# Softmax sums of an attention layer: half of them accumulated by the exponentials instead of by ones products

## Chip, cores and metric

One core of one Trainium2 chip. The metric is the device time of one execution, in microseconds (us); lower is better. The time before is the median of three runs.

## The reference, cut to what matters

A gated layer on x of 8 sequences (batches, B) of 128 tokens with 128 features: cross-attention with 16 heads of 8 features, then a mixture of experts (8 experts, 2 per token, and a shared one) behind two layer norms. The part that the change touches is the attention:

```
q = (layernorm(x) @ Wq.T) ; k = ctx @ Wk.T ; v = ctx @ Wv.T      # 16 heads of 8
scores = einsum('bhqd,bhkd->bhqk', q, k) * 8 ** -0.5
scores = where(causal, scores, -1e9)
attn = softmax(scores, axis=-1)          # exp(s - max) / sum over keys
x = x + tanh(g_xattn) * (einsum('bhqk,bhkd->bhqd', attn, v) @ Wo.T)
x = x + tanh(g_ffn) * moe(layernorm(x))
```

## The kernel before, in words

The program has three stages. Up to about 102 us it runs the attention of the eight batches; then comes a short serial stage that finishes the routing of tokens to experts, and from about 119 us on it works through 23 tiles of routed tokens and adds up the results.

**Units.** The 16 heads of a batch are handled in four units of four heads (SETS = ROWS = 4; unit w of a pair of batches is batch c = w // 4, set s = w % 4). For each unit:

- TensorE writes the mask (L789, a bf16 identity product of 512 columns) and the scores (L792, with 32 rows of q against the zero-padded keys kz) into one of four PSUM banks. These are issued for two units at a time (`scores`).
- VectorE takes the negated row maxima of the four heads (L566, `negmax`).
- ScalarE computes P = exp(score - max), four instructions of 128 x 128 (L452, `expo`).
- TensorE transposes P (L802, `weights_T`). For the sets in WARM_SETS, which is set 1, it first writes the mask product of 512 columns into the same bank (L800); the transposes overwrite it, and nothing reads it.
- ScalarE copies the transposed P out of PSUM (L459, `p_out`).
- TensorE multiplies it by two zero-padded operands (L814, `values`): four products with the values Vz into the columns 0 to 127 of the bank Ob, and four with Oz, which holds ones, into the columns 128 to 255. Over the four units these leave, for each head feature (partition) and query (column), the weighted sum of values and the softmax sum.

After the fourth unit VectorE takes the reciprocal of the sums (L572) and multiplies (L575, both in `weigh`) to get aT, which TensorE projects with Wo (L822, `out_proj`). An f32 product shows as two records each of LDWEIGHTS and MATMUL, a transpose as one of each.

**Order.** Each engine has one in-order stream, written out by hand in a function `pair` for each engine: for each unit a few fixed steps, with work of the neighbouring batches put between. For TensorE:

- s = 0: transposes of the unit before, scores of sets 2 and 3, `values` of the unit before that (set 2 of the batch before), queries of the next batch (L771), `rank`;
- s = 1: transposes of unit 0, `values` of set 3 of the batch before, transpose of the normalised x of two batches on (`x_T`, L766), value projection (L781), then the wait for VectorE's copy xT (L557) and `n_T` (L830), the transpose of the second norm's output of two batches back;
- s = 2: transposes of unit 1 (with L800), scores of sets 0 and 1 of the next batch, `values` of unit 0, `out_proj` (L822), `logits` (L834);
- s = 3: transposes of unit 2, `values` of unit 1, keys of two batches on (L776).

VectorE's stream has, at s = 0, `keys_out` (L551) and two maxima; at s = 1 `weigh`, `x_out` (L557) and `n_out` (L561); at s = 2 two maxima, then `top` (L595 to L599) and `route` (L604 to L609), the routing of the batch two back; at s = 3 `residual` (L581 to L589), which makes X2 and its variance. GpSimd waits for that variance (L362), computes the second norm (L369, L372, L374, `normed`), and then the first norm of a later batch (xn, L356, `normalise`), which `x_T` transposes. ScalarE's stream has `q_out` (L440) at s = 1, ahead of the exponentials of unit 1; then for each unit `expo` and the `p_out` of the unit before; `v_out` (L445) at s = 2.

All four exponentials' banks, P, PT, kz, qT and Vz have two or four buffers; Ob and aT have one.

Of the kernel before, what the change touches and what calls it, by code (L numbers as in the profile page):

```python
# [6 lines left out]
B, T, D = 8, 128, 128  # L7
H, HD = 16, 8
SETS, ROWS = 4, 4
# [9 lines left out]
VW = SETS * (T + HD)  # L19
EPS = 1e-5  # L20
GU, DN = 2 * F, FC * D
WARM_SETS = (1,)
SKIP = 4096
NW = D + 1
ROOM = B * T
# [10 lines left out]
def gated_layer(nc, x_h, ctxT_h, vec_h, wsmall_h, wgu_h, wdn_h, const_h, out_h):  # L36
    f32, f32r, bf16, i32, u32 = mybir.dt.float32, mybir.dt.float32r, mybir.dt.bfloat16, mybir.dt.int32, mybir.dt.uint32
    ALU, ACT, AX = mybir.AluOpType, mybir.ActivationFunctionType, mybir.AxisListType.X
    ctx = ExitStack()
    with ctx:  # L40
        def sb(name, shape, dt=f32):
            return ctx.enter_context(nc.sbuf_tensor(name, shape, dt))

        def sem(name):
            return ctx.enter_context(nc.semaphore(name))
# [12 lines left out]
        identb = sb("identb", [T, T], bf16)  # L58
        ltb = sb("ltb", [T, T], bf16)
        maskb = sb("maskb", [T, SETS, T], bf16)  # L60
# [14 lines left out]
        nm = sb("nm", [T, 4, SETS])  # L75
        P = sb("P", [T, 2, ROWS, T])
        PT = sb("PT", [T, 2, ROWS, T])
        rec = sb("rec", [D, T])
        aT = sb("aT", [D, T])
        wo = sb("wo", [D, D])  # L80
# [64 lines left out]
        def sems(name, n):  # L145
# [27 lines left out]
            sems(n, 4) for n in ("gat", "sca", "wgt", "pe_gT", "pe_g", "pe_gu",  # L173
                                 "pe_y", "a_gT", "a_s", "v_h", "a_y", "v_si"))
        p_go = sem("p_go")
        v_f1, v_out, st_o = sem("v_f1"), sem("v_out"), sem("st_o")

        block = ctx.enter_context(nc.Block())
# [8 lines left out]
        def unit_done(eng, list_, i, w):  # L187

            q, m = divmod(w, SETS)
            if not isinstance(i, int) or i + q >= 0:  # L190
                eng.wait_ge(list_[m], i + (q + 1))

        def seq_done(eng, s, i, c):

            if not isinstance(i, int) or i + c >= 0:
                eng.wait_ge(s, i + (c + 1))
# [11 lines left out]
        def has(i, c):  # L208

            return not isinstance(i, int) or 0 <= i + c < B  # L210
# [130 lines left out]
        def _(pool):  # L341
# [2 lines left out]
            pool.memset(fill[:, 0:D], 0.0).then_inc(p_fill, 1)  # L344
            pool.memset(fill[:, D:NW].bitcast(i32), SKIP).then_inc(p_fill, 1)
            pool.memset(Oz[:, :], 0.0).then_inc(p_set, 1)
            pool.wait_ge(p_set, 3)
            pool.memset(own(Oz[:, :]), 1.0).then_inc(p_set, 1)
            pool.wait_ge(v_ve1, 1)
            pool.tensor_tensor(r1[:, :], ve1[:, :], mhalf[:, :], ALU.pow).then_inc(p_r1, 1)  # L350
# [80 lines left out]
        def _(act):  # L431
# [16 lines left out]
            def expo(i, w):  # L448
                unit_done(act, v_max, i, w)
                unit_done(act, pe_T, i, w - 2)  # L450
                for j in range(ROWS):
                    last = act.activation(P[:, w % 2, j, :], Sb[w % 4][:, j * T:(j + 1) * T], ACT.Exp,  # L452
                                          bias=nm[:, w % 4, j:j + 1])
                last.then_inc(a_exp[w % 4], 1)

            def p_out(i, w):
# [20 lines left out]
            last = B - 2  # L477
# [40 lines left out]
        def _(dve):  # L518
# [50 lines left out]
            def weigh(i, c):  # L569
# [4 lines left out]
                seq_done(dve, pe_wo, i, c - 1)  # L574
                dve.tensor_tensor(aT[:, :], Ob[:, 0:T], rec[:, :], ALU.mult).then_inc(v_att, 1)  # L575

            def residual(i, c):

                b = i + c
                seq_done(dve, pe_wo, i, c)  # L580
                dve.scalar_tensor_tensor(X2[:, seq(b)], Mi[:, 0:D], tg[:, 0:1], X[:, seq(b)], ALU.mult,  # L581
                                         ALU.add).then_inc(v_x2, 1)
                seq_done(dve, v_x2, i, c)
                dve.bn_stats(st2[:, c % 2, :], X2[:, seq(b)]).then_inc(v_st2, 1)
                dve.wait_ge(v_st2, 2 * b + 1)
                seq_done(dve, p_n, i, c - 2)
                dve.bn_aggr(mv2[:, c % 2, :], st2[:, c % 2, :]).then_inc(v_st2, 1)
                dve.wait_ge(v_st2, 2 * b + 2)
                dve.tensor_scalar(ve2[:, c % 2:c % 2 + 1], mv2[:, c % 2, 1:2], 1.0 + EPS, EPS * EPS, ALU.mult,  # L589
                                  ALU.add).then_inc(v_ve2, 1)  # L590
# [10 lines left out]
            def route(b):  # L601

                routed(dve, b, IX)
                dve.tensor_tensor(M[:, b], iota8[:, :].unsqueeze(1).to_broadcast((T, 2, E)),  # L604
                                  ix8[:, b, 0:2].unsqueeze(2).to_broadcast((T, 2, E)), ALU.is_equal).then_inc(v_route, 1)
                routed(dve, b, OH)
                dve.tensor_tensor(Mb[:, b, :], M[:, b, 0, :], M[:, b, 1, :], ALU.add).then_inc(v_route, 1)
                routed(dve, b, MB)
                dve.tensor_tensor(cum[:, b + 1, :], cum[:, b, :], Mb[:, b, :], ALU.add).then_inc(v_route, 1)  # L609
# [34 lines left out]
            def pair(i):  # L644
                for w in range(8):
                    c, s = divmod(w, SETS)
                    if s == 0 and has(i, c + 1):
                        keys_out(i, c + 1)
                    if s == 0:
                        negmax(i, w + 2)  # L650
                        negmax(i, w + 3)
                    if s == 1 and has(i, c - 1):
                        weigh(i, c - 1)
                    if s == 0 and has(i, c - 3):
                        place(i + c - 3)
                    if s == 1 and has(i, c + 2):
                        x_out(i, c + 2)
                    if s == 1 and has(i, c - 2):
                        n_out(i, c - 2)
                    if s == 2 and has(i, c + 1):  # L660
                        negmax(i, w + 2)
                        negmax(i, w + 3)
                    if s == 2 and has(i, c - 2):
                        top(i + c - 2)
                        route(i + c - 2)
                    if s == 3 and has(i, c - 1):
                        residual(i, c - 1)
            for i in range(0, B, 2):
                pair(i)
            last = B - 2  # L670
# [87 lines left out]
        def _(pe):  # L758
# [36 lines left out]
            def weights_T(i, w):  # L795
                unit_done(pe, a_exp, i, w)
                unit_done(pe, a_PT, i, w - 1)
                if w % SETS in WARM_SETS:

                    pe.matmul(Tb[:, :], identb[:, :], maskb[:, :, :].rearrange("p s t -> p (s t)"), start=True, stop=True)  # L800
                for j in range(ROWS):
                    last = pe.transpose(Tb[:, j * T:(j + 1) * T], P[:, w % 2, j, :], ident)  # L802
                last.then_inc(pe_T[w % 4], 1)

            def values(i, w):
                c, s = divmod(w, SETS)

                if s == 0:
                    seq_done(pe, a_v, i, c)
                    seq_done(pe, v_att, i, c - 1)  # L810
                for o, wide in ((0, Vz[:, c % 2, :]), (T, Oz[:, :])):
                    for j in range(ROWS):
                        g = slice(32 * j, 32 * j + 32)
                        last = pe.matmul(Ob[g, o:o + T], wide[:, s * T + 32 * j:s * T + 32 * j + 32], PT[:, w % 2, j, :],  # L814
                                         start=(s == 0 and o == 0), stop=(s == SETS - 1 and o == T), skip_group_check=True)
                last.then_inc(pe_PV[w % 4], 1)

            def out_proj(i, c):
# [33 lines left out]
            seq_done(pe, v_kz, 0, 0)  # L852
            x_T(0, 0)
            queries(0, 0)
            pe.wait_ge(p_set, 4)
            pe.wait_ge(v_setup, 1 + 4)
            scores(0, 0, (0, 1))
            x_T(0, 1)
# [155 lines left out]
```

## Time and profile before

| | us |
|---|---|
| median of 3 runs | 194.03 |
| lowest, highest | 192.86, 194.91 |
| profiled execution, device time | 194.99 |
| its span, first to last instruction | 192.4 |
| TensorE busy in the span | 144.8 (75%) |
| VectorE, ScalarE, GpSimd busy | 88.1, 84.1, 69.9 |

The profiled execution's own time, 194.99 us, is 2.6 us above its span. Times in the rows count from the span's start. A row of a timeline merges instructions of one group that run one after the other: its length goes from the first start to the last end, and ends of matmuls are modelled, so that a group's rows overlap; what a group costs the stream is best read from its start to the next group's start. Some matmul records are missing.

### The profile page before, as it was taken

Reading aid. Unit: us, or ns where it says so; the run is one execution under the profiler, and the core shown is the slowest. Engines: PE = TensorE matmul, PEld = TensorE weight load, DVE = VectorE, ACT = ScalarE, POOL = GpSimd, SP = SyncE. Lnnn points to the kernel's source line nnn. Section 1 sums busy time; section 2 is a strip of 40 time slices with the busy share of each in tenths; the row PEclk is TensorE's granted clock in tenths of the full one; section 3 lists DMA queues with packets and bytes.
Section 4 is the critical chain, followed back from the end, with each engine's and each line's share of the span. In section 5 each row is a group of like instructions: output and inputs, shape, how many; then the busy total and the mean of one; then the engine's idle time right before and its main releaser. Section 6 shows DMA issues by size and latency. Waiting matters only on the chain.

```text
span 192.4 us, 4309 instructions
## 1 busy us (share of the span) xinstructions
PE 144.8 (75%) x1305; PEld 103.8 (54%) x1319; DVE 88.1 (46%) x300; ACT 84.1 (44%) x255; POOL 69.9 (36%) x89
## 2 busy tenths in 40 slices
PE   0239999897979798999976738898998989799000
PEld 0112546564645554565553217787998988698000
DVE  0623524554857768486764881122241322222335
ACT  2001466767476576567854012343434443243300
POOL 4171000060381818254548463142542542334300
PEclk9999999999999999999999786999999999999755
DMA  6674050406939198101000013678776767770073
GB/s 178 172 123 110 0 123 3 125 2 114 89 107 156 44 168 180 45 2 33 0 29 12 19 53 111 193 202 226 218 229 195 202 204 194 214 211 32 6 231 91
DMA packets 24435, 22.37 MB, mean 116 GB/s; under 512 B 1999, under 2 KB 20692, under 8 KB 24416
## 3 DMA queue, kind: packets, MB, share of 16 engines
q1 hardware_dynamic: 22480, 19.19, 43.5%
q0 software_dynamic: 1248, 2.11, 3.2%
q10 hardware_dynamic: 688, 0.83, 1.2%
q8 instruction: 10, 0.16, 0.4%
q14 instruction: 9, 0.07, 0.1%
HBM read 15.19 MB, written 7.38 MB: 117 GB/s over the span
## 4 chain that ended last, share of the span: by engine, by line
PE 41%; SPq 19%; issue 12%; DVE 10%; DMA 9%; POOL 4%; ACT 3%; POOLq 0%; DVEq 0%; ACTq 0%
PE bank L792 10%; PE bank L814 7%; PE bank L802 7%; SPq L313 5%; SPq L316 5%; SPq L307 5%; SPq L309 4%; PE bank L789 4%; PE bank L952 3%; DMA X<-in_x 3%; DMA YG<-y_d 3%; DVE rec L572 2%; PE bank L771 2%; PE bank L961 2%; DMA XG<-xg_d 2%
## 5 line engine op out<-in xcount | busy, mean ns | idle before, releaser
L452 ACT ACTIVATE P<-bank,nm 128x128 f32<-128x128 f32 x128 | 36.7, 387 | 4.5 <-DVE nm L566 4.5
L415 POOL DMA_INDIRECT y_d<-Y,sring x23 | 22.3, 970 | 36.7 <-issue 35.5
L952 PE MATMUL bank<-gT,WG 128*128 128x128 f32 x276 | 34.7, 276 | 0.0
L952 PEld LDWEIGHTS bank<-gT,WG 128*128 128x128 f32 x276 | 32.6, 192 | 0.2 <-issue 0.2
L566 DVE TENSOR_REDUCE nm<-bank 128x4 f32<-128x512 f32 x32 | 20.6, 686 | 21.7 <-PE bank L792 20.1
L730 DVE TENSOR_TENSOR gH<-gS,bank 128x384 f32<-128x384 f32 x23 | 12.7, 554 | 38.2 <-issue 16.4
L459 ACT ACTIVATE PT<-bank 128x512 f32<-128x512 f32 x32 | 19.5, 609 | 15.7 <-PE bank L802 15.6
L362 POOL TENSOR_TENSOR r<-ve,mhalf 128x1 f32<-128x1 f32 x8 | 4.6, 571 | 48.6 <-DVE ve L589 48.4
L802 PE MATMUL bank<-cst,P 128*128 128x128 f32 x128 | 20.6, 285 | 1.2 <-ACT PT L459 1.0
L792 PE MATMUL bank<-kz,qT 32*128 32x512 f32 x64 | 19.9, 702 | 0.0
L961 PE MATMUL bank<-WD,gH 128*128 x138 | 19.3, 276 | 0.1
L386 POOL DMA_INDIRECT xg_d<-nr,sloti x16 | 16.5, 1032 | 7.8 <-DVE sloti L619 4.3
L961 PEld LDWEIGHTS bank<-WD,gH 128*128 128x128 f32 x138 | 17.2, 192 | 0.3 <-issue 0.3
L802 PEld LDWEIGHTS bank<-cst,P 128*128 128x128 f32 x128 | 15.6, 150 | 2.5 <-issue 1.9
L508 ACT ACTIVATE Y<-bank 128x128 f32<-128x128 f32 x23 | 6.4, 277 | 19.8 <-PE bank L961 13.6
L504 ACT ACTIVATE gS<-bank 128x384 f32<-128x384 f32 x23 | 11.3, 490 | 8.6 <-PE bank L952 7.2
L814 PE MATMUL bank<-PT,Vz 128*32 128x128 f32 x256 | 13.6, 285 | 0.4 <-DVE aT L575 0.4
L814 PE MATMUL bank<-PT,Oz 128*32 128x128 f32 x256 | 12.9, 273 | 0.0
L814 PEld LDWEIGHTS bank<-PT,Vz 128*32 128x32 f32 x256 | 5.1, 107 | 14.1 <-issue 10.7
L932 PE MATMUL bank<-cst,XG 128*128 128x128 f32 x23 | 7.0, 306 | 6.5 <-DMA XG<-xg_d 5.5
L440 ACT ACTIVATE qT<-bank 128x128 f32<-128x128 f32 x8 | 2.2, 277 | 19.0 <-PE bank L771 19.0
L789 PE MATMUL bank<-maskb,identb 128*128 128x512 bf16 x22 | 8.7, 446 | 1.1 <-ACT qT L440 0.6
(119 smaller groups left out, 185.7 us busy)
## 6 DMA issues: line engine op xcount, KB each, us to landing
WG<-in_wgu SPq DMA_DIRECT2D x23, 384.0 KB
xg_d<-fill SPq DMA_DIRECT2D x8, 516.0 KB, 6.7
WD<-in_wdn SPq DMA_DIRECT2D x3, 512.0 KB, 8.4
XG<-xg_d SPq DMA_DIRECT2D x23, 64.5 KB
cT<-in_ctxT SPq DMA_DIRECT2D x8, 64.0 KB
X<-in_x SPq DMA_DIRECT2D x2, 256.0 KB, 5.1
YG<-y_d SPq DMA_DIRECT2D x2, 256.0 KB, 4.3
YG<-y_d ACTq DMA_DIRECT2D x2, 256.0 KB, 4.7
```

The lines of the kernel that those rows point to most:

```text
L386: pool.indirect_dma_start(xg_d, bass.IndirectOffsetOnAxis(sloti[:, b, k:k + 1], 0), nr[:, b, k, :], None, bounds_check=XROWS - 1, oob_is_e ...
L415: pool.indirect_dma_start(y_d, bass.IndirectOffsetOnAxis(sring[:, m % 4:m % 4 + 1], 0), Y[:, m % 4, :], None, bounds_check=PAIRS - 1, oob_ ...
L452: last = act.activation(P[:, w % 2, j, :], Sb[w % 4][:, j * T:(j + 1) * T], ACT.Exp, bias=nm[:, w % 4, j:j + 1])
L459: act.activation(PT[:, w % 2], Tb[:, :].rearrange("p (j t) -> p j t", j=ROWS), ACT.Copy)\
L566: dve.tensor_reduce(nm[:, w % 4, :], Sb[w % 4][:, :].rearrange("p (j t) -> p j t", j=ROWS), AX, ALU.max, negate=True).then_inc(v_max[w % 4 ...
L730: dve.tensor_tensor(gH[:, m % 2, :], gS[:, m % 2, :], TU[m % 2][:, 0:F], ALU.mult).then_inc(v_h[m % 4], 1)
L789: pe.matmul(Sb[g][:, :], identb[:, :], maskb[:, :, :].rearrange("p s t -> p (s t)"), start=True, stop=False)
L792: pe.matmul(Sb[g][:, :], qT[r, c % 2, :], kz[r, c % 2].rearrange("p j t -> p (j t)"), start=False, stop=True).then_inc(pe_S[g], 1)
L802: last = pe.transpose(Tb[:, j * T:(j + 1) * T], P[:, w % 2, j, :], ident)
L814: last = pe.matmul(Ob[g, o:o + T], wide[:, s * T + 32 * j:s * T + 32 * j + 32], PT[:, w % 2, j, :], start=(s == 0 and o == 0), stop=(s == ...
L952: last = pe.matmul(bk[:, f:f + T], WG[:, m % 4, o + f:o + f + T], gT[:, m % 2, :], start=True, stop=True)
L961: last = pe.matmul(TY[(m - 1) % 2][:, 0:D], gH[:, (m - 1) % 2, f * T:(f + 1) * T], WD[:, f, bass.ds(e, D)], start=(f == 0), stop=(f == FC ...
```

## The change

The constant WARM_SETS goes, and with it the product at L800; SUMMED = 2 comes. For the sets 0 and 1 of each batch the four exponentials also accumulate the sum of their row (`accum_out`) into a small tile `sums`, and the four products with Oz are left out. A new VectorE step, `sums_out`, copies these eight sums for each query, each repeated eight times, into a zeroed tile `rx` (128 x 64 of its 128 x 128 elements). One f32 product of rx with the identity, in `values` of set 2, adds them to the sums columns of Ob. For sets 2 and 3 the Oz products stay. GpSimd zeroes rx once at the start.

```diff
-WARM_SETS = (1,)
+SUMMED = 2
...
+        sums = sb("sums", [T, 2, SUMMED, ROWS])
+        rx = sb("rx", [T, D])
...
+            pool.memset(rx[:, :], 0.0).then_inc(p_set, 1)
+            pool.wait_ge(p_set, 4)
...
             def expo(i, w):
                 unit_done(act, v_max, i, w)
                 unit_done(act, pe_T, i, w - 2)
+                c, s = divmod(w, SETS)
+                if s == 0:
+                    seq_done(act, v_rx, i, c - 2)
                 for j in range(ROWS):
+                    if s < SUMMED:
+                        last = act.activation(P[:, w % 2, j, :], Sb[w % 4][:, j * T:(j + 1) * T], ACT.Exp,
+                                              bias=nm[:, w % 4, j:j + 1], accum_out=sums[:, c % 2, s, j:j + 1])
+                    else:
...
+            def sums_out(i, c):
+                unit_done(dve, a_exp, i, SETS * c + SUMMED - 1)
+                seq_done(dve, pe_rx, i, c - 1)
+                dve.tensor_copy(rx[:, :].rearrange("p (j s e) -> p s j e", j=ROWS, s=SETS)[:, 0:SUMMED],
+                                sums[:, c % 2].unsqueeze(3).to_broadcast((T, SUMMED, ROWS, HD))).then_inc(v_rx, 1)
...
                     if s == 2 and has(i, c - 2):
                         top(i + c - 2)
                         route(i + c - 2)
+                    if s == 2:
+                        sums_out(i, c)
                     if s == 3 and has(i, c - 1):
                         residual(i, c - 1)
...
             def weights_T(i, w):
                 unit_done(pe, a_exp, i, w)
                 unit_done(pe, a_PT, i, w - 1)
-                if w % SETS in WARM_SETS:
-                    pe.matmul(Tb[:, :], identb[:, :], maskb[:, :, :].rearrange("p s t -> p (s t)"), start=True, stop=True)
...
                 for o, wide in ((0, Vz[:, c % 2, :]), (T, Oz[:, :])):
+                    if o and s < SUMMED:
+                        continue
                     for j in range(ROWS):
...
+                if s == SUMMED:
+                    seq_done(pe, v_rx, i, c)
+                    pe.matmul(Ob[:, T:2 * T], rx[:, :], ident, start=False, stop=False, skip_group_check=True).then_inc(pe_rx, 1)
                 last.then_inc(pe_PV[w % 4], 1)
```

## Rows read from the trace of the kernel before

**Rows 1.** Chain that ended last, in order of time: start, length, what.

```profile
24.41 0.59 PE bank L800
...
64.91 0.97 DVE rec L572
...
75.60 0.97 DVE rec L572
```

**Rows 2.** Windows: start:end, length, busy PE, PEld, DVE, ACT, POOL, then PEclk, DMA, GB/s.

```profile
14.00:23.00 9.00, 8.34 (x21) 3.37 (x22) 3.75 (x10) 1.77 (x8) 0.79 (x1) 1.00 0.24 59
...
64.50:75.20 10.70, 9.55 (x116) 5.79 (x111) 7.32 (x24) 6.74 (x24) 5.42 (x8) 1.00 0.77 118
```

**Rows 3.** Timeline of a steady batch, TensorE: start, us, engine, line, operation, [idle before].

```profile
65.44 0.33 PE L766 MATMUL bank<-cst,xn 128*128 128x128 f32 x1 [0.60 <-POOL xn L356]
...
66.44 0.33 PE L830 MATMUL bank<-cst,nr 128*128 128x128 f32 x1 [0.44 <-DVE xT L557]
66.83 0.60 PE L802 MATMUL bank<-cst,P 128*128 128x128 f32 x4
...
67.79 1.13 PE L792 MATMUL bank<-kz,qT 32*128 32x512 f32 x4
68.84 0.42 PE L814 MATMUL bank<-PT,Vz 128*32 128x128 f32 x8
69.09 0.40 PE L814 MATMUL bank<-PT,Oz 128*32 128x128 f32 x8
69.42 0.49 PE L822 MATMUL bank<-wo,aT 128*128 128x128 f32 x2
69.74 0.29 PE L834 MATMUL bank<-wsm,NT 128*128 128x8 f32 x2
```

**Rows 4.** Timeline, VectorE and GpSimd: the same steady batch.

```profile
66.11 0.28 DVE L557 COPY xT<-bank 128x128 f32<-128x128 f32 x1
...
71.23 0.16 DVE L609 TENSOR_TENSOR cum<-cum,Mb 128x8 bf16<-128x8 bf16 x1
71.31 0.34 DVE L581 SCALAR_TENSOR_TENSOR X<-bank,tg,X 128x128 f32<-128x128 f32 x1
...
72.47 0.57 POOL L362 TENSOR_TENSOR r<-ve,mhalf 128x1 f32<-128x1 f32 x1 [4.54 <-DVE ve L589]
...
75.27 0.79 POOL L356 TENSOR_SCALAR xn<-X,mv,r 128x128 f32<-128x128 f32 x1
```

**Rows 5.** Timeline: two places elsewhere that price single instructions.

```profile
96.00 0.38 PE L800 MATMUL bank<-maskb,identb 128*128 128x512 bf16 x1
...
96.22 0.60 PE L802 MATMUL bank<-cst,P 128*128 128x128 f32 x4
...
111.67 0.23 DVE L694 TENSOR_TENSOR over<-tots,thr 128x64 f32<-128x64 f32 x1
```

**Rows 6.** ScalarE's smallest instruction, from the groups by shape.

```profile
L434 ACT ACTIVATE tg<-vec 128x2 f32<-128x2 f32 x1 | 0.2, 203 | 5.5 <-DMA vec<-in_vec 5.5
```

**Rows 7.** Timeline, ScalarE: the same steady batch.

```profile
74.47 0.28 ACT L440 ACTIVATE qT<-bank 128x128 f32<-128x128 f32 x1 [1.80 <-PE bank L771]
74.64 1.14 ACT L452 ACTIVATE P<-bank,nm 128x128 f32<-128x128 f32 x4
75.64 0.62 ACT L459 ACTIVATE PT<-bank 128x512 f32<-128x512 f32 x1
```

**Rows 8.** Waits, whole span: TensorE's L800 for ScalarE: us in total, times, longest.

```profile
PE bank L800 <- ACT PT L459: 1.3, 3, 0.5
```

**Rows 9.** Timeline of the first batches: the same TensorE work, slow and fast.

```profile
19.63 2.08 PE L792 MATMUL bank<-kz,qT 32*128 32x512 f32 x4
...
22.23 1.06 PE L802 MATMUL bank<-cst,P 128*128 128x128 f32 x4
...
26.63 1.13 PE L792 MATMUL bank<-kz,qT 32*128 32x512 f32 x4
```

**Rows 10.** The page, part 2: granted TensorE clock in 40 slices of the span, in tenths.

```profile
PEclk9999999999999999999999786999999999999755
```

More of the change, by code:

```diff
@@ L175, in gated_layer @@
         p_go = sem("p_go")
+        v_rx, pe_rx = sem("v_rx"), sem("pe_rx")
         v_f1, v_out, st_o = sem("v_f1"), sem("v_out"), sem("st_o")
@@ L346, in _ @@
             pool.memset(Oz[:, :], 0.0).then_inc(p_set, 1)
-            pool.wait_ge(p_set, 3)
+            pool.memset(rx[:, :], 0.0).then_inc(p_set, 1)
+            pool.wait_ge(p_set, 4)
             pool.memset(own(Oz[:, :]), 1.0).then_inc(p_set, 1)
@@ L450, in expo @@
                 unit_done(act, pe_T, i, w - 2)
+                c, s = divmod(w, SETS)
+                if s == 0:
+                    seq_done(act, v_rx, i, c - 2)
                 for j in range(ROWS):
-                    last = act.activation(P[:, w % 2, j, :], Sb[w % 4][:, j * T:(j + 1) * T], ACT.Exp,
-                                          bias=nm[:, w % 4, j:j + 1])
+                    if s < SUMMED:
+                        last = act.activation(P[:, w % 2, j, :], Sb[w % 4][:, j * T:(j + 1) * T], ACT.Exp,
+                                              bias=nm[:, w % 4, j:j + 1], accum_out=sums[:, c % 2, s, j:j + 1])
+                    else:
+                        last = act.activation(P[:, w % 2, j, :], Sb[w % 4][:, j * T:(j + 1) * T], ACT.Exp,
+                                              bias=nm[:, w % 4, j:j + 1])
                 last.then_inc(a_exp[w % 4], 1)
@@ L854, in _ @@
             queries(0, 0)
-            pe.wait_ge(p_set, 4)
+            pe.wait_ge(p_set, 5)
             pe.wait_ge(v_setup, 1 + 4)
```

## Prediction

> **What bounds the kernel now.** I read the chain that ended last first, then one steady batch of the timeline engine by engine, the windows, and the first batches for the clock. In the chain the reciprocal of a batch comes at 64.91 and again at 75.60 us: a batch takes 10.69 us, and from 43.5 to 86.3 us four such intervals follow each other [rows 1]. In a window of 10.70 us TensorE is busy 9.55 us, VectorE 7.32, ScalarE 6.74, GpSimd 5.42 [rows 2]. So the attention is a TensorE stage with one hole in each batch. The hole is at s = 1: x_T starts at 65.44 when GpSimd's xn is there, and n_T only at 66.44, after VectorE's copy xT of 66.11 to 66.39 [rows 3, 4]. That copy stands in VectorE's stream behind the reciprocal (64.91 to 65.88) and aT. Had the reciprocal come sooner, the copy would have waited for x_T alone, whose end is 65.77. There is about 0.30 us between this second chain and the first. From the stage's end the routing and the expert tiles hang on the last batch in a serial way, so what the attention gains or loses I carry to the end one to one.
>
> The second chain is closed in itself: n_T, transposes, masks, scores, maxima, routing (its last step cum at 71.23), residual (71.31), GpSimd from 72.47 to the end of xn at 76.06, x_T, xT, n_T [rows 3, 4]. Removing products that are not in it cannot shorten it.
>
> **The change part by part.** All durations are distances from start to start.
>
> - Oz products gone in two of four units. One such group runs from 69.09 to 69.42, the Vz group before it from 68.84 to 69.09 [rows 3]. What follows needs its 128-column weight load either way, so the shorter distance goes: 2 x 0.25 = 0.50 us a batch, all in TensorE's stream.
> - L800 gone: from 96.00 to 96.22, 0.22 us [rows 5]. It is in both chains.
> - The product with rx, f32, two records: like L822, 69.42 to 69.74, 0.32 us [rows 3]. The ends are 0.22 (the distance of L800) and 0.49 (L822's whole row); I take 0.32, the same shape. It sits ahead of the next batch's queries. Behind its wait for rx would stand queries, rank and the transposes of unit 3; but rx is written at about 71.4 us and used at about 73.9, so nothing waits.
> - TensorE's stream in a steady batch: -0.50 - 0.22 + 0.32 = -0.40 us, to 10.29.
> - `sums_out` on VectorE: 64 elements for each partition. The trace has a 128 x 64 operation of 0.23 us [rows 5]; two small steps next to each other are 0.08 us apart [rows 4]. I take 0.20, near the row of its size; it removes nothing there, so no gain is possible. It stands ahead of `residual`, in the second chain, behind exponentials that are long done. The second chain: 10.69 - 0.30 (the distance to the first) - 0.22 + 0.20 = 10.37 us. This is now the longer one. So a steady batch gains 0.32 us, and four intervals 1.28 us.
> - Accumulating on ScalarE: no row shows it. I expect one small instruction behind each exponential that writes the sum out, eight a batch. Lower end 0. The smallest instruction of this engine has 0.203 us [rows 6]; neighbours overlap by about 0.13 us, since four exponentials of 0.38 us each take 1.14 us (and qT, of 0.28 us, is 0.17 us ahead of the first) [rows 7]. With that overlap an addition costs 0.07, without it 0.20, and if also the next exponential's overlap is lost, 0.33; the far end is an exponential's own 0.39. I take 0.15, between the first two, 0.60 us for a unit.
> - What hides it: in the steady batch the copy PT of unit 0 (75.64 to 76.26) is done about 0.9 us before L800 of the next batch [rows 3, 7]. In the changed kernel queries, and with them qT, the exponentials of unit 1 and that copy, come 0.40 us sooner plus four additions: 75.98 us plus 4 additions for the transposes of unit 1, which would start at 66.62 + 10.37 = 76.99. The cover of 1.0 us holds up to 0.25 us each. Then ScalarE is the bound: a batch of 9.36 us plus four additions.
> - Where it is not hidden: L800 waited for ScalarE's PT three times, 1.3 us in all [rows 8]. These are the first two batches and the seventh, which has no xT to wait for. There 0.60 us goes onto the path, against 0.22 (the first batch, 0.43 at the half clock) and, for the other two, 0.18 more of products. First batch +0.17, second +0.20, seventh +0.20.
> - The eighth batch: -0.50 - 0.22 + 0.32 on TensorE, -0.40; a `sums_out` of 0.20 stands ahead of the seventh residual, which the closing stage waits for: -0.20 in all.
> - Zeroing rx on GpSimd and the new waits of ScalarE for v_rx of two batches back: nothing; GpSimd is idle before 9 us, and those values are a batch old.
>
> Sum: -1.28 + 0.17 + 0.20 + 0.20 - 0.20 = -0.91 us. Against the profiled execution of 194.99 that is 194.1; this execution was 0.96 us above the median of 194.03, so the forecast for a median is 193.1 us. The stage loses 3.2 us of TensorE work (0.40 in eight batches) and gains 0.9, because two other chains lie close behind.
>
> The Trainium skill (ScalarE: Activation LUTs, What ACT_TABLE_LOAD costs) says that an ACTIVATE with immediates takes 186 ns plus 0.833 ns an element and that neighbours overlap by about 93 ns. The overlap measured here is larger, 0.13 us (0.38 less a third of 1.14 - 0.38) [rows 7]. By that page an addition would be an estimated 0.09 us, and the sum -1.6 us instead of -0.9. Nothing of it enters the sum.
>
> **The rivals.**
>
> 1. *TensorE's clock comes later or falls: slower.* From 14 to 23 us TensorE is busy 8.34 of 9.00 us, and still runs at the lower of its two levels, 1.2 GHz, although the granted clock reads 1.00 there: four records of the scores take 2.08 us, at 26.63 they take 1.13 us [rows 2, 9]. The four transposes at 22.23 are slow too, and the speed comes only after L800 (24.41), the next transposes and two masks [rows 1, 9]. L800, a full product of 512 columns, stands in the stretch just ahead of the rise, and the change takes it and half of the ones products away. Where the clock would rise half a batch later, TensorE's work of that half (its stream without the hole, some 8.4 us a batch, hence 4.2) takes twice as long, less the 0.5 us of hole: +3.6 us, 196.7. The point from which it decides: an eighth of a batch at the lower level eats the whole gain (0.9 of some 7.4 us for a full one), and 0.4 of a batch makes it slower by over 1%. For it: the rows just named, and the low clock again in slices 23 to 25 and in the last three [rows 10]. Against it: in the attention the granted clock never drops through holes of 1 us, and half of Oz products is a small share. The Trainium skill (TensorE: Matmul & The Clock Gate, Part 4: PE-mode transpose) says that transposes do not count as activity for the clock. By this rule the stretches of transposes lose their one full product with L800, and this rival would be the likely case; the trace agrees so far as the clock was still low after the slow transposes at 22.23 [rows 9]. Chance 0.27.
> 2. *The additions are nearly free.* With 0 us each, the first batch gains 0.43, the second, seventh 0.40 each, the four steady ones 1.28, the last 0.20: -2.7 us, 191.3. For it: ScalarE is busy only 6.74 of 10.70 us [rows 2]. Against it: no instruction of this engine, however small, has less than 0.203 us [rows 6]. Chance 0.23.
> 3. *ScalarE becomes the bound.* With 0.33 to 0.39 us each a batch takes 10.68 to 10.92 us: 0 to +0.9 for four, +0.9 to +1.2 for each of three, -0.2: +2.5 to +4.2 us, 196.5 to 198.2. For it: an addition must wait for its exponential's end. Against it: the engine's rows all overlap [rows 7]. Chance 0.10.
>
> **How the numbers follow.** The forecast has the remaining 0.40. Its own spread (additions of 0.07 to 0.25, the rx product 0.22 to 0.49, `sums_out` 0.08 to 0.23) is 191.8 to 194.9. The range reaches to most of rivals 1 and 2: 190.6 to 197.0. A measurement of this kernel tells about 1% from no change, 192.1 to 196.0 us here. Faster by over 1%: nearly all of rival 2 and a third of the forecast, less what the clock takes, 0.33. Slower by over 1%: most of rivals 3 and 1 (0.25), and a little of the forecast, 0.27. Within 1%: 0.40.
>
> **What would show it.** In the changed profile: no L800; half as many Oz records; two records a batch of a product rx with the identity, 0.3 us apart from what follows; a new ScalarE instruction behind each of 64 exponentials, whose distance to the next tells the addition; a copy rx of about 0.2 us between cum and residual. The reciprocals of the steady batches should be 10.3 to 10.4 us apart, with x_T still waiting for xn and the copy xT now following x_T rather than aT. L802 of unit 1 should wait for PT in the first two batches and the seventh. The forecast is wrong if steady scores groups have 2.0 us instead of 1.1 anywhere in the attention, if the first fast group comes well after 27 us (rival 1), or if PT of unit 0 ends the wait of the transposes in steady batches too (rival 3).

## The result, and the profile after

The changed kernel takes 197.72 us in the median of 10 runs (195.51 to 198.81), the kernel before 195.0 us in 10 runs (192.86 to 197.99). The ratio is 1.0148, with a 95% interval of 1.0085 to 1.0211: slower by 1.5%. This ratio and those below leave out, for each kernel, the runs over 1.5% above its fastest; with all runs counted the medians give 1.014 here. The forecast was 193.1 us with a range of 190.6 to 197.0.

The profiled execution took 197.89 us. First its page, parts 1 and 2.

```profile
span 195.8 us, 4157 instructions
...
PE   0249899999898979798985756688999989899100
...
PEclk9999999999999999999999955899999999999855
```

The granted clock answers to [rows 10]: high through the attention, as far as this line tells. The timeline of TensorE in the first batches tells more (columns as in [rows 9]).

```profile
23.03 0.64 PE L801 MATMUL bank<-wsm,cT 128*128 128x128 f32 x2
24.52 1.09 PE L819 MATMUL bank<-cst,P 128*128 128x128 f32 x4 [0.85 <-ACT PT L470]
...
26.39 2.08 PE L812 MATMUL bank<-kz,qT 32*128 32x512 f32 x4
...
33.05 2.08 PE L812 MATMUL bank<-kz,qT 32*128 32x512 f32 x4
...
37.09 1.06 PE L819 MATMUL bank<-cst,P 128*128 128x128 f32 x4
38.08 0.43 PE L833 MATMUL bank<-PT,Vz 128*32 128x128 f32 x8
...
40.62 1.13 PE L812 MATMUL bank<-kz,qT 32*128 32x512 f32 x4
```

In the kernel before, the scores group at 26.63 us had 1.13 us [rows 9]. Here the groups at 26.39 and 33.05 us still have 2.08 us, the transposes at 37.09 are slow, and only from 38.08 us on are products fast: TensorE stays at the lower of its two levels for some 11 us longer. The first reciprocal of a batch stands at 38.79 us instead of 33.91: +4.9 us. From it to the last one are 66.91 us instead of 68.38: -1.5 us. Behind the last one both executions take 90.1 us. These three make the +3.4 us between the spans, 192.4 and 195.8 us.

The steady batches, in the chain that ended last, as in [rows 1]:

```profile
48.15 0.97 DVE rec L583
...
58.61 0.97 DVE rec L583
...
69.07 0.97 DVE rec L583
...
79.52 0.97 DVE rec L583
```

A steady batch takes 10.46 us instead of 10.69. TensorE in one of them, answering to [rows 3] (the rx product is L837, the transposes L819, `values` L833, keys L796):

```profile
69.73 0.33 PE L786 MATMUL bank<-cst,xn 128*128 128x128 f32 x1 [0.73 <-POOL xn L360]
...
70.61 0.33 PE L852 MATMUL bank<-cst,nr 128*128 128x128 f32 x1 [0.31 <-DVE xT L568]
70.77 0.60 PE L819 MATMUL bank<-cst,P 128*128 128x128 f32 x4
...
73.61 0.63 PE L819 MATMUL bank<-cst,P 128*128 128x128 f32 x4
74.18 0.43 PE L833 MATMUL bank<-PT,Vz 128*32 128x128 f32 x8
74.53 0.49 PE L796 MATMUL bank<-cT,wsm 128*128 128x128 f32 x2
75.03 0.63 PE L819 MATMUL bank<-cst,P 128*128 128x128 f32 x4
...
77.31 0.40 PE L833 MATMUL bank<-PT,Oz 128*32 128x128 f32 x8
77.65 0.49 PE L837 MATMUL bank<-cst,rx 128*128 128x128 f32 x2
77.97 0.39 PE L791 MATMUL bank<-xT,wsm 128*128 128x128 f32 x2
```

And ScalarE and VectorE in the same batch, answering to [rows 4] and [rows 7] (L470 is the copy PT, L592 the copy rx, L599 the residual, L460 the exponentials with sums):

```profile
74.28 0.60 ACT L470 ACTIVATE PT<-bank 128x512 f32<-128x512 f32 x1 [1.08 <-PE bank L819]
...
75.17 0.16 DVE L627 TENSOR_TENSOR cum<-cum,Mb 128x8 bf16<-128x8 bf16 x1
75.25 0.19 DVE L592 COPY rx<-sums 128x64 f32<-128x64 f32 x1
75.36 0.34 DVE L599 SCALAR_TENSOR_TENSOR X<-bank,tg,X 128x128 f32<-128x128 f32 x1
...
78.57 0.36 ACT L460 ACTIVATE P<-bank,nm 128x128 f32<-128x128 f32 x1
...
78.82 0.20 ACT L460 ACTIVATION_READ_ACCUMULATOR P<-bank,nm 128x1 f32 x1
78.91 0.37 ACT L460 ACTIVATE P<-bank,nm 128x128 f32<-128x128 f32 x1
```

x_T still waits for GpSimd's xn, and the chain that ended last still goes from TensorE's products to the reciprocal and on to the copy xT (70.27 us), not by x_T, which ends at 70.06. The copy rx moves the residual 0.19 us away from cum (75.17 to 75.36), where it was 0.08. What the change uncovers is something else: keys are issued at 74.53, the transposes of unit 3 behind them only at 75.03, 0.50 us later; before this distance was 0.32 to 0.33. They wait for the copy PT of unit 2 (74.28 to 74.88). From the transposes of unit 2 to those of unit 3 there are 1.42 us now; before, from 69.89 to 71.35, there were 1.46. The four products with Oz between them had covered the copy and were nearly free. Those of unit 0 did give their price back: from Vz to `out_proj` it is 0.35 us now (72.79 to 73.14) and was 0.58 (68.84 to 69.42). But the rx product takes 0.22 us of it: from queries, or from rx ahead of them, to the transposes there were 0.38 us (73.94 to 74.32) and are 0.60 (77.65 to 78.25).

The read of the accumulator is an instruction of its own, 64 times (columns as in [rows 6]):

```profile
L460 ACT ACTIVATION_READ_ACCUMULATOR P<-bank,nm 128x1 f32 x64 | 13.7, 214 | 0.0
```

It lasts 0.214 us, but overlaps on both sides: two exponentials with sums start 0.34 us apart (78.57, 78.91), without sums 0.25 us. The addition is 0.09 us each, 0.36 us a unit. An accumulator read is called a read from here on.

### The profile page after: what moved, and what is told of

Its sections match the earlier page's. It is cut to its first block, busy times and chain, and to the rows that moved or that the text cites. A ratio compares the mean times of both kernels' runs of the same rounds, so it can differ in the third digit from the quotient of the medians.

```text
span 195.8 us, 4157 instructions
## 1 busy us (share of the span) xinstructions
PE 148.1 (76%) x1191; PEld 103.5 (53%) x1199; DVE 91.0 (46%) x308; ACT 90.1 (46%) x319; POOL 70.3 (36%) x90
## 4 chain that ended last, share of the span: by engine, by line
PE 41%; SPq 20%; issue 12%; DVE 9%; DMA 9%; POOL 4%; ACT 4%; POOLq 0%; DVEq 0%; ACTq 0%
PE bank L812 11%; PE bank L819 7%; PE bank L833 6%; SPq L316 5%; SPq L310 5%; SPq L319 4%; PE bank L809 4%; SPq L312 4%; DMA X<-in_x 3%; DVE rec L583 2%; DMA YG<-y_d 2%; PE bank L974 2%; ACT P L460 2%; PE bank L796 2%; PE bank L844 2%
## 5 line engine op out<-in xcount | busy, mean ns | idle before, releaser
L470 ACT ACTIVATE PT<-bank 128x512 f32<-128x512 f32 x32 | 19.5, 610 | 11.9 <-PE bank L819 11.9
L460 ACT ACTIVATE P<-bank,nm 128x128 f32<-128x128 f32 x64 | 22.6, 374 | 4.5 <-DVE nm L577 4.5
L819 PE MATMUL bank<-cst,P 128*128 128x128 f32 x128 | 22.2, 301 | 2.9 <-ACT PT L470 2.4
L812 PE MATMUL bank<-kz,qT 32*128 32x512 f32 x64 | 21.8, 764 | 0.0
L819 PEld LDWEIGHTS bank<-cst,P 128*128 128x128 f32 x128 | 16.2, 158 | 5.2 <-ACT P L460 2.6
L463 ACT ACTIVATE P<-bank,nm 128x128 f32<-128x128 f32 x64 | 18.7, 406 | 0.0
L833 PE MATMUL bank<-PT,Vz 128*32 128x128 f32 x256 | 14.3, 298 | 0.6 <-DVE aT L586 0.6
L460 ACT ACTIVATION_READ_ACCUMULATOR P<-bank,nm 128x1 f32 x64 | 13.7, 214 | 0.0
L833 PEld LDWEIGHTS bank<-PT,Vz 128*32 128x32 f32 x256 | 5.2, 111 | 15.9 <-issue 11.9
```

The lines of the kernel that those rows point to most:

```text
L470: act.activation(PT[:, w % 2], Tb[:, :].rearrange("p (j t) -> p j t", j=ROWS), ACT.Copy)\
L812: pe.matmul(Sb[g][:, :], qT[r, c % 2, :], kz[r, c % 2].rearrange("p j t -> p (j t)"), start=False, stop=True).then_inc(pe_S[g], 1)
```

## The experiments

Three explanations stood at the start. The clock theory: TensorE's clock rises late because L800 and half of the ones products are gone. The ScalarE theory: the reads cost the time directly. The chance theory: the rise falls differently in each run, whatever the kernel, and the loss is elsewhere. Each kernel was timed in turns with the kernel before, and ratios are to those runs of before. Their median was 195.0 us for the changed kernel, 194.82 for the four variants behind it in the table, 195.51 for the four behind them and 195.43 for the last four. There were 12 runs of the kernels "before, no L800", "L800 in first batch", "early fill" and "hole filled", and 6 of the other variants. "Start" is the distance from the first scores group to the first reciprocal in the kernel's one profile, "batches" that from the first reciprocal to the last.

| kernel | median us | ratio (95% interval) | start | batches |
|---|---|---|---|---|
| before | 195.0 | 1 | 18.78 | 68.38 |
| changed | 197.72 | 1.0148 (1.0085 to 1.0211) | 23.93 | 66.91 |
| changed, L800 back | 197.62 | 1.020 (1.0123 to 1.0278) | 21.42 | 68.55 |
| before, no L800 | 192.56 | 0.9872 (0.9814 to 0.993) | 17.92 | 67.05 |
| changed, L800 in first batch | 195.35 | 1.0062 (1.0014 to 1.0111) | 22.29 | 67.32 |
| changed, early fill | 195.07 | 1.0062 (1.0012 to 1.0112) | 21.36 | 67.32 |
| no L800, reads only | 196.04 | 1.009 (1.003 to 1.015) | 21.41 | 67.81 |
| changed, no reads | 194.72 | 0.9906 (0.9791 to 1.0021) | 21.87 | 66.59 |
| sums from the second batch | 193.33 | 0.9909 (0.9828 to 0.9991) | 20.83 | 67.32 |
| fill, no L800 | 189.3 | 0.9729 (0.9661 to 0.9798) | 14.76 | 67.09 |
| changed, fill | 191.24 | 0.9799 (0.971 to 0.9887) | 15.11 | 67.32 |
| before, fill | 190.78 | 0.9813 (0.9748 to 0.9878) | 14.95 | 68.41 |
| no L800, reads, fill | 190.49 | 0.9827 (0.9755 to 0.9898) | 15.13 | 67.81 |
| changed, hole filled | 192.61 | 0.9922 (0.9889 to 0.9955) | 18.26 | 67.58 |

### L800 put back in the changed kernel

```diff
                 unit_done(pe, a_PT, i, w - 1)
+                if w % SETS == 1:
+                    pe.matmul(Tb[:, :], identb[:, :], maskb[:, :, :].rearrange("p s t -> p (s t)"), start=True, stop=True)
                 for j in range(ROWS):
```

> The changed kernel with the mask product of unit 1 (before's L800) put back in every batch; the accumulated sums stay. Clock theory (the loss is the late rise of TensorE's clock, and it is late because L800 is gone): four records of scores take about 1.1 us from about 27 us on, the first reciprocal starts near 34 us instead of 38.8, and the time is below before's by the gain in the steady batches, about 0.2 us a batch less the 0.2 us product: 0 to 1 us faster than before. ScalarE theory (the accumulator reads are the loss): the time stays where the changed kernel is, 1 to 2% above before, and the scores group at 33 us is fast. If the missing ones products alone keep the clock low, the scores groups up to 35 us stay at 2.0 us.

Ratio 1.020. Steady batches went back to 10.67 us. In the profile the scores group at 26.76 us was still slow, the one at 32.88 us fast. So L800 doesn't save the start: the clock theory in its L800 form fails here, and time and scores are as the ScalarE theory had them.

### The kernel before without L800

```diff
-                if w % SETS in WARM_SETS:
-                    pe.matmul(Tb[:, :], identb[:, :], maskb[:, :, :].rearrange("p s t -> p (s t)"), start=True, stop=True)
```

> The kernel before without L800, nothing else changed; all ones products stay. Clock theory in its L800 form: the first fast scores group comes some batches' parts later than 26.6 us, first reciprocal at 36 to 39 us, time 1 to 2% above before. If the ones products are what the clock needs, or if the late rise is chance, it rises near 27 us as before, and the time is 0 to 1 us below before (0.2 us a batch).

Ratio 0.9872. TensorE of this kernel, first batch (L799 transposes, L789 masks, L792 scores, L811 `values`):

```profile
23.06 0.63 PE L781 MATMUL bank<-wsm,cT 128*128 128x128 f32 x2
24.18 1.00 PE L799 MATMUL bank<-cst,P 128*128 128x128 f32 x4 [0.48 <-ACT PT L459]
25.01 0.59 PE L789 MATMUL bank<-maskb,identb 128*128 128x512 bf16 x2
25.54 1.13 PE L792 MATMUL bank<-kz,qT 32*128 32x512 f32 x4
...
26.84 0.40 PE L811 MATMUL bank<-PT,Oz 128*32 128x128 f32 x8
```

The clock is up at the masks of 25.01 us (0.53 us to the next group, against 0.99 in the changed kernel), before the first product with Oz (26.84) has run. So neither L800 nor any ones product is needed for an early rise; up to there TensorE's stream in the changed kernel differs only in its transposes, which start at 24.52 instead of 24.18, behind the copy PT. The distance from the start of the value projection (L781, L801 in the changed kernel) is 1.12 us here and 1.49 there, 0.37 us more, which is four reads. A steady batch takes 10.47 us, as in the changed kernel with all its other edits: L800 alone explains the whole gain per batch.

### L800 in the first batch alone, in the changed kernel

```diff
+                if w % SETS == 1 and i + w // SETS == 0:
+                    pe.matmul(Tb[:, :], identb[:, :], maskb[:, :, :].rearrange("p s t -> p (s t)"), start=True, stop=True)
```

> The changed kernel with the mask product of unit 1 put back in the first batch alone. Clock theory, with the start as the only place of the loss: the same early rise as with L800 everywhere and no product in the other seven batches, so the time is 1 to 2 us below before. If the product is also needed to keep the clock up in the steady batches, later scores groups fall back to 2.0 us and the time is no better than the changed kernel's. ScalarE theory: as the changed kernel, 1 to 2% above before.

Ratio 1.0062, which neither theory had: the clock was not lost again in the steady batches, but the start (22.29 us) was not early either. Against the changed kernel (1.0148) the intervals overlap, so whether it helped is not decided.

### An early fill in the changed kernel

```diff
+            pe.wait_ge(p_set, 2)
+            for _ in range(5):
+                pe.matmul(Tb[:, :], Vz[:, 0, 0:T], Vz[:, 0, 0:4 * T], start=True, stop=True)
             pe.wait_ge(ld_small, 16)
```

> The changed kernel with five f32 products of 512 columns (a zeroed tile with itself, result not used) issued at about 2 us, while TensorE waits for its first operands, some 8.5 us at the lower level. Clock theory: if work ahead of the attention counts, the first scores group at 15 us is fast already (1.1 us, not 2.08), the first reciprocal comes 5 to 10 us sooner than in the changed kernel, and the time is 3 to 6 us below before. If the clock falls back in the thin stretch behind, or products of zeros do not count, the first groups stay at 2.08 us and the time is that of the changed kernel, up to 1 us more if the products delay the start. ScalarE theory: no change.

Ratio 1.0062, and the first scores group took 2.08 us. The windows (columns as in [rows 2]) show why:

```profile
5.00:6.00 1.00, 1.00 (x3) 0.38 (x2) 0.00 (x0) 0.00 (x0) 0.00 (x0) 1.00 1.16 339
...
7.00:8.00 1.00, 1.00 (x5) 0.52 (x4) 1.00 (x6) 0.08 (x1) 0.00 (x0) 1.00 0.44 127
...
9.00:10.00 1.00, 0.00 (x0) 0.00 (x0) 1.00 (x6) 0.00 (x0) 1.00 (x1) 1.00 0.16 47
...
12.00:13.00 1.00, 0.62 (x3) 0.50 (x2) 0.29 (x1) 0.00 (x0) 1.00 (x2) 0.50 1.02 101
```

The granted clock reads 0.50 from 12 us on. The ten records of the fill took 6.2 us. Their weight loads start 0.86 us apart up to 4.52 us and 0.43 us apart from 5.28 us on, so the clock did rise during them, while TensorE ran nothing but products of zeros. It fell after TensorE had stood still from 8.5 to 11.8 us, ahead of the attention. From 15 us on this kernel has the stream of the changed one, and its scores group at 32.79 us was fast, where the changed kernel's at 33.05 us was not: when the late rise comes also differs with the same stream.

### The reads alone

The kernel before without L800, all ones products kept, the sums written to a tile that nothing reads.

```diff
+                    if s < 2:
+                        last = act.activation(P[:, w % 2, j, :], Sb[w % 4][:, j * T:(j + 1) * T], ACT.Exp,
+                                              bias=nm[:, w % 4, j:j + 1], accum_out=sums[:, c % 2, s, j:j + 1])
```

> The kernel before without L800 (192.6 us) and with the sums of the exponentials of sets 0 and 1 accumulated into a tile that nothing reads; all ones products stay. Two rival causes of the late first batches: (a) the reads on ScalarE hold the transposes of unit 1 back in the first batch (a hole of 0.85 us instead of 0.48 us on TensorE at 24 us) and the clock then rises later; (b) the ones products missing behind 26 us keep it low once it has not risen. By (a) this kernel is as slow as the changed one, 196 to 198 us, first reciprocal 36 to 39 us. By (b) it is at 192.6 to 194, first reciprocal 33 to 35 us, and the steady batches stay at 10.47 us, since the reads have 1 us of cover there.

Ratio 1.009 against 0.9872 without the reads: 2.2%. By the medians, each over that of its runs of before (196.04 over 195.51, 192.56 over 194.82), it is 1.4%. So 64 small instructions cost some 3 to 4 us. They do little in the steady batches (10.47 us both) and +0.36 us in the second and the seventh (9.80 against 9.44, 9.64 against 9.27). The rest is the start (L805 transposes, L798 scores, L817 `values`):

```profile
24.60 1.09 PE L805 MATMUL bank<-cst,P 128*128 128x128 f32 x4 [0.85 <-ACT PT L465]
...
26.47 2.07 PE L798 MATMUL bank<-kz,qT 32*128 32x512 f32 x4
...
30.96 0.66 PE L817 MATMUL bank<-PT,Oz 128*32 128x128 f32 x8
31.54 0.80 PE L782 MATMUL bank<-cT,wsm 128*128 128x128 f32 x2
32.13 0.67 PE L805 MATMUL bank<-cst,P 128*128 128x128 f32 x4
```

The transposes start 1.49 us behind the value projection, 0.37 us later than without the reads, the scores of 26.47 us are slow, and TensorE is slow to about 32 us, with all ones products present. So a late start needs no missing products; the first reciprocal, at 36.36 us, and the time are those of (a).

### The products alone

The changed kernel with the accumulation taken out; the tile of sums is set to 1 once, so that the softmax sums of sets 0 and 1 are ones.

```diff
-                                              bias=nm[:, w % 4, j:j + 1], accum_out=sums[:, c % 2, s, j:j + 1])
+                                              bias=nm[:, w % 4, j:j + 1])
...
+            pool.memset(sums[:, :, :, :], 1.0).then_inc(p_set, 1)
```

> The changed kernel without the accumulation: the exponentials write no sums, the tile of sums is set to 1 once and the copy rx and its product stay, the eight ones products of sets 0 and 1 stay out (the softmax sums of those heads are then those ones). By (a), the reads, this kernel has the start of the kernel without L800: first reciprocal 32 to 34 us, time about 192 us. By (b), the missing products, it has the changed kernel's start, 36 to 39 us, and about 196 us. If run-to-run phase alone decides the rise, all of these kernels show both kinds of start over their runs.

Ratio 0.9906 against 1.0148 with the reads: 2.4%. But it rests on two of its six runs (191.29 and 193.51 us). All six have a median of 194.72 us, 0.996 of before's 195.51, against 1.014: 1.8%. Neither 192 nor 196 us came. The runs are spread up to 196.91 us, and the one profiled had a late start although its wait ahead of the transposes was the short one, 0.48 us. Against the kernel without L800 and with all products (0.9872, by the medians 0.988) it is 0.3 to 0.8% slower, with an interval up to 1.0021. So a part of the missing products in the loss, by these figures up to 1.5 us, is neither shown nor excluded.

### Accumulated sums from the second batch on

```diff
-                    if s < SUMMED:
+                    if s < SUMMED and not (isinstance(i, int) and i + c == 0):
...
-                    if o and s < SUMMED:
+                    if o and s < SUMMED and i + c > 0:
...
-                if s == SUMMED:
+                    if s == SUMMED and i + c == 0 and o == 0:
+                        last.then_inc(pe_rx, 1)
+                if s == SUMMED and i + c > 0:
```

> The changed kernel with the first batch as before (four sets of ones products, no accumulated sums in it); from the second batch on as changed. If the start is the only place of the loss, the first reciprocal comes at 32 to 34 us as without L800, and with the unchanged 66.9 us from the first reciprocal to the last this runs at 192 to 193 us, 1% below before. If the loss only moves to the next batch, second reciprocals come 1 to 3 us late and the time is 194 to 196 us.

Ratio 0.9909: 2.4% comes back. The edit takes the reads out of the first batch and puts its ones products back too, so it shows where the loss lies, in the first batch, and does not part the two. Its runs are spread again (191.31 to 195.96 us), and the profile shows a late start, with the first reciprocal at 35.85 us instead of the expected 32 to 34:

```profile
24.31 1.09 PE L824 MATMUL bank<-cst,P 128*128 128x128 f32 x4 [0.49 <-ACT PT L473]
25.19 1.06 PE L814 MATMUL bank<-maskb,identb 128*128 128x512 bf16 x2
26.18 2.08 PE L817 MATMUL bank<-kz,qT 32*128 32x512 f32 x4
```

Up to the masks TensorE does here what it does in the kernel before without L800, behind a wait as short, yet the masks take 0.99 us to the next group, where there they took 0.53. So with the short wait the clock can rise early or late.

### A fill up to the attention, without L800

To the kernel before without L800, unused products are added where TensorE waits at the start.

```diff
+            def fill_in(times, wide):
+                for _ in range(times):
+                    pe.matmul(Tb[:, 0:wide], Oz[:, 0:T], Oz[:, 0:wide], start=True, stop=True)
+            pe.wait_ge(p_set, 4)
+            fill_in(5, 4 * T)
...
             seq_done(pe, v_kz, 0, 0)
+            fill_in(3, 4 * T)
             x_T(0, 0)
+            fill_in(1, T)
             queries(0, 0)
+            fill_in(2, T)
             pe.wait_ge(p_set, 4)
```

> The kernel before without L800, with unused f32 products put where TensorE waits ahead of the attention: five of 512 columns at 2 us, three more behind the first value projection, one of 128 columns ahead of the first queries and two behind them. In the early-fill run the granted clock rose and fell again by 12 us, in the hole before x_T. Clock theory: bridging that hole keeps the upper level, the scores groups at 15 and 19 us take 1.13 us instead of 2.08, the first reciprocal comes at 27 to 30 us and the time is 188 to 190 us. If the thin work of the first batch lets the clock fall anyway, the first groups are fast and later ones slow, and the time is 191 to 194 us.

189.3 us, ratio 0.9729: the fastest kernel of the study. Its TensorE at the start (L847 is the fill):

```profile
2.73 6.41 PE L847 MATMUL bank<-Oz 128*128 128x512 f32 x10 [2.73 <-POOL Oz L348]
...
10.53 2.84 PE L847 MATMUL bank<-Oz 128*128 128x512 f32 x6 [0.94 <-DVE kz L551]
...
15.51 1.13 PE L792 MATMUL bank<-kz,qT 32*128 32x512 f32 x4
...
18.19 1.13 PE L792 MATMUL bank<-kz,qT 32*128 32x512 f32 x4
...
22.01 0.63 PE L799 MATMUL bank<-cst,P 128*128 128x128 f32 x4 [1.00 <-ACT PT L459]
```

The scores groups at 15.51 and 18.19 us take 1.13 us, and stay fast. The first reciprocal comes 14.76 us behind the first scores, 3.2 us sooner than the early start without a fill.

### The fill with the three other kernels

The same fill in the changed kernel, in the kernel before, and in the one with the reads alone. The edit is the one above.

> The changed kernel with the same fill ahead of the attention as the best kernel so far (189.3 us, 0.973 of before), so that TensorE's clock is up from the start in both. If the change loses time only through the late rise of the clock, most of the loss is gone: first reciprocal at 30.3 to 31 us, 66.9 us from there to the last, and 188.5 to 190 us. If the reads or the missing ones products cost time of their own, apart from the clock, it stays 3 to 5 us above 189.3.

> The kernel before, with its L800, and the same fill. L800's own price with the clock up: 0.22 us in each of six or seven batches, so 1.3 to 1.7 us above 189.3, 190.6 to 191. If L800 had helped the clock in the kernels without a fill, its price here is larger than the 1.3% seen there.

> The kernel before without L800, with the accumulated sums (read by nothing) and the fill. The reads without the clock's part: 0.36 us in each of the second and the seventh batch and as much in the first, so 190 to 190.6 us against 189.3; without the fill the reads cost 3.5 us. If they again cost 3 us or more, the clock is not what they act through.

With the clock up from the start the reads cost 1.2 us by the medians and 1.9 by the ratios, instead of 3 to 4. The traces give 1.1: +0.37 us in the start (15.13 against 14.76), +0.72 in the batches (67.81 against 67.09). L800 costs 1.5 us (190.78 against 189.3); without the fill it was 1.3% or 2.5 us, the same within the intervals. The changed kernel, at 191.24 us 1.2 us above the range expected for it, falls from 1.0148 to 0.9799 of before and stands beside the kernel before with the same fill (0.9813): with the late clock gone its loss is gone, and what is left is no difference that these times can show. By the traces it gains 0.9 us (68.41 to 67.32 in the batches, 14.95 to 15.11 in the start). The profiled execution of the changed kernel with the fill had the granted clock at 0.50 from 101 to 103 us already, and took 92.1 us behind the last reciprocal instead of 89.5 in the kernel before with the fill. One profile does not say whether that belongs to the change; it is left open.

### The hole filled

```diff
             def weights_T(i, w):
+                if i + w == 1:
+                    for _ in range(2):
+                        pe.matmul(Ob[:, 0:T], Oz[:, 0:T], ident, start=True, stop=True)
                 unit_done(pe, a_exp, i, w)
```

The two products write to the bank of the weighted sums ahead of the first batch, whose sums come out different by them.

> The changed kernel, no fill ahead, but two unused f32 products of 128 columns in TensorE's wait ahead of the transposes of unit 1 of the first batch, the wait that the reads lengthened from 0.48 to 0.85 us. If it is this hole that keeps the clock low past 26 us, the clock rises by 29 us in most runs and the time is 193 to 195 us. If not, the time stays at 197 to 198 us, 1.5% above before.

192.61 us over 12 runs, 0.9922 of before where the changed kernel has 1.0148, so by the ratios 4.4 us less, from two products whose result has no use:

```profile
23.11 0.63 PE L801 MATMUL bank<-wsm,cT 128*128 128x128 f32 x2
23.54 1.06 PE L818 MATMUL bank<-cst,Oz 128*128 128x128 f32 x4
24.59 0.98 PE L822 MATMUL bank<-cst,P 128*128 128x128 f32 x4
25.41 0.59 PE L809 MATMUL bank<-maskb,identb 128*128 128x512 bf16 x2
25.94 1.13 PE L812 MATMUL bank<-kz,qT 32*128 32x512 f32 x4
```

They fill the wait (L818). The transposes start at 24.59, no sooner than in the changed kernel (24.52), and yet the masks behind them are fast at 25.41 and so is all that follows. All 12 runs lie between 191.65 and 193.36 us, nearly all below the 193 to 195 expected, where the kernel before, run in turns with it, spreads over 7.6 us (193.28 to 200.89 in 17 runs). So it is not the delay of the transposes that keeps the clock low, but TensorE's standing still ahead of them. The chance theory is half right. The same stream had an early and a late rise in different kernels, and the times of the kernel before and of several variants are spread; that the rise differs between runs of one kernel is inferred from this, since each kernel has one profile. By it a longer wait makes the late rise more frequent. The start is also not all of the spread: behind the last reciprocal the profiles of the fourteen kernels take 88.2 to 92.1 us.

## Why the prediction was wrong

- **The bound and the path.** Right: the attention's gain or loss went to the end one to one (90.1 us behind the last reciprocal in both profiles).
- **Which step failed.** "Where it is not hidden: ... First batch +0.17". The place was right: the transposes of unit 1 of the first batch wait for the reads. But the price was taken as the wait alone. The wait stands in the stretch in which TensorE's clock rises, and with 0.37 us more of it the clock rose late: the start took 23.93 us instead of 18.78 in the profiles, +5.15 us where +0.17 was put. The reads alone (1.009 against 0.9872) bring the loss, and the two products in that wait take it away (0.9922 against 1.0148). How the 5.15 us divide is open: the profiles of four other kernels with the reads and without a working fill show starts of 21.36 to 22.29 us, and a part of the missing products is not excluded.
- **Rival 1** named what happened (a clock that comes later, 196.7 us; its own figures, 4.2 less 0.5, give 3.7 us rather than 3.6) and had 0.27. Its cause was wrong for L800: without it the clock rose at 25 us, with it back in the changed kernel it did not by 28. For the ones products it was not needed: with all of them present the reads alone gave a late start. The Trainium skill's sentence on transposes (TensorE: Matmul & The Clock Gate, Part 4: PE-mode transpose), on which I leaned for it, is neither shown nor refuted here: all fills were products, none was of transposes.
- **The addition.** 0.15 us expected, 0.09 measured, within the bounds of 0 to 0.39. The estimate from the Trainium skill (ScalarE: Activation LUTs, What ACT_TABLE_LOAD costs), 0.09 us, came out and my middle did not; its parts did so less well, since the read lasts 0.214 us and overlaps more. I should have kept the overlap: a read starts before its exponential's end (78.82 against 78.93 us).
- **The steady batch.** 10.37 us expected, 10.46 measured. L800's 0.22 was right to 0.01. The 0.25 for the Oz group of unit 1 failed: it had covered the copy PT of unit 2, and 1.46 us between the two transposes became 1.42. The group of unit 0 gave 0.23, and the rx product took 0.22 of it where 0.32 was put. The second chain did not take over: TensorE's own stream, put at 10.29, set the 10.46. Of 0.32 us a batch 0.23 came, as much as L800's removal gives alone.
- **Second, seventh batch.** The reads are exposed there as said; measured alone +0.36 us each, four additions. In the changed kernel with the fill, against before with the fill, the second batch is +0.15 us and the seventh +0.27, where +0.20 each was put.
- **The inner sum.** Over all, with the clock equal, the traces give -0.9 us, and the sum was -0.91. That was luck: the four steady batches gave 0.93 us instead of 1.28 and the eighth 0.58 instead of 0.20; the times do not resolve it. What the forecast had no term for is 3 to 5 us.
- **Rivals 2 and 3** did not occur: the reads are neither free nor the bound of a steady batch.
- **The range.** Its upper end was half a batch of TensorE's work at the lower level, 8.4 us long. The profile shows some 11 us more at that level.

## What to carry to other kernels

Where rows show the same instruction at two speeds, find the stretch in which it changes, and do not price an edit that lengthens a wait ahead of it by the wait alone: ask how long the stretch at the lower level would go on. If a kernel's own runs spread more than its engines explain (5 to 8 us here), look at where the clock rises in several of them. Eleven unused products in TensorE's first waits gave the kernel before 1.9% (0.9813), and with L800 taken out as well 2.7%; L800's removal alone gave 1.3%. Before taking products out, look at what they cover: between a transpose and the next one that waits for its copy they may be free.

## What the runs showed that I had not expected

- ACTIVATION_READ_ACCUMULATOR lasts 0.214 us but adds 0.09 us to an exponential of 0.37 us.
- In the changed kernel the granted clock reads 1.00 up to 37 us, while its products run at half speed. In the run with the early fill it reads 0.50 in the same place, from 13 us on, at the same speed (2.08 us for the scores): a reading of 1.00 ahead of the first recorded change is no sign of the upper level here.
- Two f32 products of 128 columns, about 1 us at the lower level in a wait of 0.85 us that was there anyway, made the kernel 4.4 us faster by the ratios.
- The changed kernel with the fill still has its wait behind the reads, 1.36 us ahead of the transposes at 23.04 us, and the clock stays up through it: the scores at 24.03 us take 1.13 us.
